# VectorE's turn in the attention stage: the comparison first, four set numbers loaded behind it, four turns in the loop body

## The edit

The turn of VectorE now opens with the comparison of group t-1. Behind it the four set numbers of group t-7 are loaded, then comes the last operation of `select`, now of group t-4, and then the additions and the other operations as before. The loop body is four turns in place of eight, and the set numbers are loaded in each turn.

```diff
@@ -1029,7 +1029,7 @@
         @block.vector
         def _(dve):
 
-            windows = Windows(nc, dve, mybir.EngineType.DVE, K.reg_kw, KWINDOWS - 1, U, 2 * RG, 7)
+            windows = Windows(nc, dve, mybir.EngineType.DVE, K.reg_kw, KWINDOWS - 1, U, 1, 0)
 
             def spread(j, b):
                 dve.wait_ge(s_kr[b], filled(j, b, RG, 16))
@@ -1066,8 +1066,12 @@
 
             def tick(t, h, has):
                 slot = lambda skew: (h - skew) % RG
+                if has(1):
+                    spread(t - 1, slot(1))
                 if has(7):
-                    w = windows.of(t - 7, (h - 7) % (2 * RG))
+                    w = windows.of(t - 7, 0)
+                if has(4):
+                    select(t - 4, slot(4), 2)
                 for u in range(U):
                     if has(7):
                         add(t - 7, slot(7), u, w[u])
@@ -1075,12 +1079,8 @@
                         select(t - 3, slot(3), u - 1)
                 if has(3):
                     select(t - 3, slot(3), 1)
-                if has(1):
-                    spread(t - 1, slot(1))
-                if has(3):
-                    select(t - 3, slot(3), 2)
-
-            ticks(dve, GROUPS, 2 * RG, 7, tick)
+
+            ticks(dve, GROUPS, RG, 7, tick)
             dve.wait_ge(s_acc, KSTEPS)
 
         @block.scalar
```

## The computation

```python
logit = jax.nn.leaky_relu(es[src] + ed[dst], NEG_SLOPE)
logit = jnp.where(mask[:, None], logit, -1e+30)
mx = jax.ops.segment_max(logit, dst, num_segments=N)
p = jnp.exp(logit - mx[dst]) * mask[:, None]
den = jax.ops.segment_sum(p, dst, num_segments=N)
alpha = p / jnp.where(den > 0, den, 1.0)[dst]
out = jax.ops.segment_sum(alpha[..., None] * x[src], dst, num_segments=N)
```

## Where the time went without the edit

| What | Value |
|---|---|
| Time, median of three runs | 5188.45 us |
| Time of the profiled execution | 5182.15 us |
| Its span | 5180.2 us |
| VectorE's additions (L1065), first and last start | 1364.5 and 2058.1 us |
| VectorE's reductions (L1045, one a turn) from 1410 to 2010 us | 37, 37, 38, 37, 37 and 38 in each 100 us: 224 in 600 us |
| First additions of five successive turns without loads between | 1700.06, 1702.19, 1704.52, 1706.67 and 1708.87 us |
| VectorE waits from 1410 to 2035 us, of the additions, "issue" | 80.4 us, 55 times, the longest 2.6 us |
| the same, for the rows' DMA (L1050) | 24.4 us, 39 times, the longest 1.7 us |
| the same, of the reduction for TensorE (L1045) | 2.8 us, 7 times |
| DMA busy share in the stage | 0.64 to 0.66 |

### One profiled run, no edit

One profiled execution on the slowest core, in us unless ns is written; L12 is line 12 of the kernel. 1 busy time (PEld: TensorE's weight loads), 2 busy tenths in 40 slices (PEclk: granted clock), 3 DMA queues, 4 the chain that ended last, 5 costly groups with the idle time before them and its releaser, 6 DMA issues. The chain is left out here.

```text
span 5180.2 us, 102507 instructions
## 1 busy us (share of the span) xinstructions
PE 3355.6 (65%) x17643; PEld 2303.1 (44%) x17644; DVE 3694.1 (71%) x11391; ACT 1174.5 (23%) x2421; POOL 3390.4 (65%) x2907
## 2 busy tenths in 40 slices
PE   5322222221477777557887888787887787878768
PEld 2111111111366666534555555454554455545547
DVE  7686555556677777877877777777777777777764
ACT  3100000001333333532222222222222222222221
POOL 3677777777444443005888888888888878888870
PEclk9655555555688888778999999999999999999989
DMA  6566666664466666337888888888888888888875
GB/s 189 173 193 194 192 195 191 194 193 136 94 158 157 158 158 161 117 121 194 184 182 181 180 179 179 177 182 179 178 179 178 181 180 180 178 179 178 181 147 156
DMA packets 714037, 891.76 MB, mean 172 GB/s; under 512 B 112381, under 2 KB 544481, under 8 KB 713726
## 3 DMA queue, kind: packets, MB, share of 16 engines
q0 software_dynamic: 217200, 396.10, 37.6%
q1 hardware_dynamic: 439758, 392.80, 26.6%
q10 hardware_dynamic: 56976, 101.87, 6.4%
HBM read 652.30 MB, written 238.06 MB: 172 GB/s over the span
## 5 line engine op out<-in xcount | busy, mean ns | idle before, releaser
L1629 POOL DMA_INDIRECT sums<-msg_bsum,k_sidx x831 | 1322.4, 1591 | 285.3 <-issue 240.7
L1766 PEld LDWEIGHTS msg_both_ps<-msg_onehot,msg_hid 128*128 128x128 f32 x3712 | 551.5, 206 | 1216.1 <-DVE msg_bsum L1673 686.6
L1643 POOL DMA_INDIRECT msg_ga<-ab,k_bsrc x832 | 826.9, 994 | 349.7 <-issue 199.4
L1779 PE MATMUL msg_pre_ps<-msg_rw,msg_lt 128*128 128x512 f32 x1856 | 1030.1, 639 | 9.2 <-DMA msg_rw<-ab 9.2
L1731 ACT ACTIVATE msg_low_ps<-msg_xs 128x512 f32<-128x512 f32 x928 | 558.0, 601 | 1985.0 <-DVE msg_xs L1700 1970.8
L680 POOL DMA_INDIRECT max_xe<-rows,l_index x832 | 810.9, 975 | 261.2 <-issue 253.3
L1766 PE MATMUL msg_both_ps<-msg_onehot,msg_hid 128*128 128x64 f32 x3712 | 615.9, 292 | 514.0 <-DVE msg_bsum L1673 500.0
L1710 DVE TENSOR_TENSOR msg_hid<-msg_xs,msg_low_ps 128x512 f32<-128x512 f32 x928 | 635.8, 685 | 89.8 <-ACT msg_low_ps L1731 72.3
L1768 PE MATMUL msg_both_ps<-msg_hid,msg_same 128*128 128x256 f32 x1856 | 653.8, 436 | 0.0
L1699 DVE TENSOR_TENSOR msg_xs<-msg_pre_ps,msg_ga 128x256 f32<-128x256 f32 x928 | 390.2, 420 | 361.6 <-issue 149.8
L1023 POOL TENSOR_TENSOR att_px<-l_outside,att_p 128x544 f32<-128x544 f32 x257 | 285.4, 1111 | 435.2 <-PE att_sum_ps L1135 303.1
(11 more groups left out here) (297 smaller groups left out, 4804.5 us busy)
## 6 DMA issues: line engine op xcount, KB each, us to landing
msg_rw<-ab SPq DMA_DIRECT2D x928, 128.0 KB
l_outside<-xe SPq DMA_DIRECT2D x1028, 72.0 KB, 2.4
xe<-max_xe SPq DMA_DIRECT2D x104, 576.0 KB, 3.0
max_src<-srcs ACTq DMA_DIRECT2D x104, 512.0 KB, 3.9
att_keyrow<-key ACTq DMA_DIRECT2D x257, 128.0 KB, 3.3
msg_lt<-in_efT SPq DMA_DIRECT2D x928, 32.0 KB
rows<-node_rows SPq DMA_DIRECT2D x50, 288.0 KB
max_begin<-begin ACTq DMA_DIRECT2D x104, 128.0 KB
```

Of the source, the lines that this page charges most:

```text
L1629: pool.indirect_dma_start(T.sums[k % 2], bass.IndirectOffsetOnAxis(ap=K.sidx[:, k:k + 1], axis=0), bsum[:, (k + 1) % SB, :], None, compute ...
L1643: pool.indirect_dma_start(ga[:, (k + 1) % RB, :], None, T.ab, bass.IndirectOffsetOnAxis(ap=K.bsrc[:, k:k + 1], axis=0)).then_inc(s_ga[k % ...
L1766: pe.matmul(fwd_ps[u % 2][:, q * WIN:(q + 1) * WIN], hid[:, b % 2, u, HID + q * P:HID + (q + 1) * P], onehot[:, b, u, :], start=True, stop ...
L1779: pe.matmul(pre_ps[u % 2][:, :], lt[:, b, u, :], rw[:, b % 2, u, :], start=True, stop=True).then_inc(s_pre, 1)
```

## Measured

New time over old: 1.0246, so slower.

The changed kernel takes 5315.09 us (median of 4 runs, 5312.52 to 5321.02) against 5187.09 us for the kernel before, measured again beside it (5184.16 to 5194.14). The ratio is 1.0246 with a 95% interval of 1.0229 to 1.0264: slower by 128 us.

A forecast was written before the change was run, and what follows sets the result against it. VectorE was taken to bound attention's turns of four blocks; late key rows gave 2.84 us a turn, taken as 2.76, 0.08 us more over 250 turns: 20 us slower, 5207 us, range 5160 to 5240.

The forecast's parts named there:

- the prediction's rival: Attention: TensorE turns keys back sooner, rows land in time; about 2.5 us a turn, kernel near 5150 us; faster given 0.28.
- Four loads a turn: VectorE, attention: of 0.32 us for four loads 0.15 us seen; turn about 2.35 us by VectorE alone, some 0.17 us less.
- The comparison that comes before its key row: VectorE, attention: key row, issued behind ScalarE's copy, lands at 1713.1, but VectorE would want it near 1711.
- The forecast of 2.76 us a turn: Attention: turn length taken after partial absorption, 0.08 us more over 250 turns, 20 us slower.
- The bound of 2.84 us: Attention: three turns to the row's landing pass in 9.0 us, the fourth adds 2.35 us; 11.35 us for four turns.
- Part of this may be absorbed.: Attention: reason for taking 2.76 us a turn in place of the 2.84 us worked out.

## Review

### Why the prediction was wrong

The prediction said 5207 us, 20 us slower, and the kernel took 5315 us, 128 us slower. It put all of the 20 us into the attention stage and nothing anywhere else. The direction was right, for attention by the mechanism that it named. For the whole kernel it was luck: 99 us came from a stage that the prediction did not look at, and they would have made the kernel slower even if attention had won the nearly 40 us of the prediction's rival (5150 us).

**The main cause was in no step.** Of the 130 us between the two profiled executions, 99 us arose in the message stage, whose source is unchanged. The change made VectorE's code 187 instructions shorter ahead of the message loop. The loop of 315 instructions then stood in such a place that after each jump back to its head VectorE started no instruction for 3.6 to 5.6 us, where it had been 0.23 us. With 64 one-element writes put ahead of the loop, which add 63 instructions, the changed kernel fell from 5315.09 to 5218.54 us and its message stage from 2747.7 to 2647.9 us. With 69 such writes, 68 instructions, put into the otherwise untouched kernel before, that one rose to 5272.85 us and its message stage to 2747.6 us. The step that failed is that all outside the attention stage stands still.

The code is fetched anew in each pass. In a window of 2300 us of the stage the changed kernel moved 273 packets of 8192 bytes on the instruction queue, with 48 jumps in it, and the kernel before 33: 240 more, or 5 packets and 41 KB a pass. Each of the 48 gaps holds one of these packets, and of the 50 gaps before none does.

The Trainium skill, page "Runtime: NRT & Kernel Launch", section "Instruction fetch mechanics", gives a rule that fits: most engines hold 32 KiB of code, two blocks of 16 KiB or 256 instructions each, and a jump to a target outside these two blocks forces a DMA before the engine can go on. By that rule, as an estimate from the page's figures, a body of 315 instructions is resident as a whole only if its head stands in the first 198 places of a block, and otherwise lies in three. The traces agree that a packet comes in each gap; the 5 packets a pass lie between two and three blocks. The four places tried agree too. Counted from the old place and within 256, the head stood at 69 (187 fewer) and at 68 with the gaps, and at 0 and at 132 (187 fewer, 63 more) without them, which fits one bad stretch of 58 places, 256 less 198, an estimate by the same figures. That the period is exactly 256 no run shows; it rests on the page, and the loop's absolute place was not read.

**Why 240 us of gaps cost 99 us.** The gaps are some 4.3 us longer than before in each of 56 passes, about 240 us. Before, GpSimd set the pace of the stage: it starts a scatter of sums every 3.19 us, 831 in all, and VectorE waited for it, 150.0 us in a window of 2300 us ahead of the running sums. These waits are 7.9 us now, so most of the gaps fell into time that VectorE had spare. What goes beyond that holds GpSimd up: its intervals over 3.29 us exceed its pace by 108 us in all, against 18 us before.

**Four loads a turn, taken to leave 0.15 us to be seen and to save 0.17 us a turn: the sign was wrong.** The prediction took four set numbers loaded in each turn, behind the comparison, to be half hidden by it. In the kernel before with four numbers loaded in each turn and nothing else changed, attention rose from 693.6 to 711.3 us, and a turn from 2.70 to 2.78 us. A load of 32 numbers took 2.108 us, one of four 0.345 us: eight of the latter are 2.8 us, so splitting the load costs more even before hiding. And the comparison of 0.35 us hides none of it. The next operation started 0.26 us after the start of the comparison before, and 0.54 to 0.68 us after it with the load between them, since the sequencer's records show the load, the register operations and the waits on semaphores one behind the other. Up to the next addition it was 0.47 us in the median turn and became 0.83 to 0.97 us. The term that was taken for 0.15 us was 0.4 to 0.5 us, and the 2.59 us saved in eight turns are 0.32 us a turn.

**The comparison that comes before its key row: right, and its size too small.** The prediction had the comparison, moved to the head of the turn, wait for a key row whose issue stands behind ScalarE's copy. With the comparison first and the 32 numbers for eight turns kept, attention took 744.1 us, and VectorE waited 63.3 us for key rows. With the row issued ahead of ScalarE's copy as well, these waits were 4.3 us and the stage 700.3 us. In the changed kernel itself the turns are longer for the loads, so the rows are less late: 21.0 us of waits. The forecast of 2.76 us a turn was 0.1 us too low: 209 turns in 600 us are 2.87 us, against 2.70 us before by the same count. The bound of 2.84 us that the prediction worked out for four turns lay nearer, but it was put together from a term for the loads that was too small, so its nearness is luck.

**"Part of this may be absorbed."** The prediction took the two costs to overlap in part. Together the two halves cost 37 us where alone they cost 18 and 50 us, so 31 us were absorbed. Taking only that stage, the change would have given about 5224 us; the changed kernel with the loop moved back took 5218.54 us.

**The way to the other side**, the prediction's strongest rival, in which the rows come in time because TensorE turns the keys back sooner, did not come about: ScalarE's issue of the row still stood behind its copy, and the waits for rows went to nearly nothing only when it no longer did. The changed kernel with both this and the loop moved back took 5187.64 us, still 0.13% above the one before.

### What to carry to other kernels

A change to one stage of an engine's program moves all the code behind it, and here a loop body of 315 instructions was fetched anew in each pass or not by that shift alone; so look at the instruction queue's packets and at the first wait of each pass in the stages that were not changed, and put some empty instructions ahead of the loop before judging the change itself. What such a gap costs depends on who sets the stage's pace: 240 us of gaps on VectorE cost 99 us, since GpSimd set it. When an operation is moved ahead by a turn, ask behind what the issue of its input stands: here a transfer was held by a copy with which it had nothing to do. Do not count a register load as hidden because an operation of the same length runs on the engine: a load of 0.345 us behind a comparison of 0.35 us moved the next operation by 0.3 to 0.4 us.

### What the runs showed of the hardware that was not expected

- The jump back to the message loop's head cost VectorE's sequencer 0.23 to 0.25 us at the two places where no instruction packet came with it, and 3.4 to 5.8 us at the two where one came each time. On the profile's page it shows mainly as the instruction queue's 361 packets in place of 87, and in the waits as one for "issue" ahead of the pass's first operation.
- A load of registers from SBUF on VectorE took 0.345 us for four numbers and 2.108 us for 32 in the attention stage, as an estimate about 0.063 us for each number and 0.09 us once. That is no fixed price: in the message stage of the kernel before the same engine took 4.4 to 5.0 us for 19 numbers, and no run shows why. The Trainium skill, page "Runtime: NRT & Kernel Launch", section "Instruction fetch mechanics", gives about 200 ns a register for loads from HBM, which no trace here has.
- The same four loads were shown as waits for "issue" in one order and as waits for TensorE in another (126.9 us), where only the sequencer's records tell what they are.
